# The small steps of three LayerNorms moved from VectorE to ScalarE in a decoder layer

**Trace summary.** One profiled execution on the slowest core, in us unless ns is written; L12 is line 12 of the kernel. 1 busy time (PEld: TensorE's weight loads), 2 busy tenths in 40 slices (PEclk: granted clock), 3 DMA queues, 4 the chain that ended last, 5 costly groups with the idle time before them and its releaser, 6 DMA issues. The chain is left out here.

```text
span 1880.3 us, 51463 instructions
## 1 busy us (share of the span) xinstructions
PE 1494.6 (79%) x19716; PEld 1180.1 (63%) x19716; DVE 1606.0 (85%) x2805; ACT 1290.9 (69%) x2198; POOL 917.7 (49%) x891
## 2 busy tenths in 40 slices
PE   0279999999999999999999999875898987000998
PEld 0257888888888888888888888752333432000887
DVE  6668999999999999999999999854885987788786
ACT  0047777777777778777777777754654987687575
POOL 5036777877877777877777878860000000000000
PEclk9799999999999999999999999977999999555999
DMA  3043444444444344444343444212375777674686
GB/s 98 11 116 104 131 112 126 122 115 120 128 115 132 110 121 122 121 120 119 120 124 112 122 129 119 71 50 101 124 267 198 262 272 288 241 261 169 221 314 233
DMA packets 231495, 279.17 MB, mean 148 GB/s; under 512 B 52304, under 2 KB 184672, under 8 KB 231264
## 3 DMA queue, kind: packets, MB, share of 16 engines
q1 hardware_dynamic: 231264, 276.06, 45.5%
HBM read 160.70 MB, written 108.79 MB: 143 GB/s over the span
## 5 line engine op out<-in xcount | busy, mean ns | idle before, releaser
L1008 POOL TENSOR_TENSOR self_p_lo<-self_p,self_p_hi 128x512 f16<-128x512 f32 x256 | 297.2, 1161 | 109.1 <-ACT self_p L734 108.9
L994 POOL TENSOR_TENSOR cross_u<-cross_y,cross_mx 128x480 f32<-128x480 f32 x256 | 252.9, 988 | 136.1 <-DVE cross_mx L861 135.1
L1008 POOL TENSOR_TENSOR cross_p_lo<-cross_p,cross_p_hi 120x512 f16<-120x512 f32 x256 | 297.1, 1161 | 6.5 <-ACT cross_p L734 6.5
L1061 POOL PARTITION_ALL_REDUCE stats<-stats x5 | 1.8, 357 | 458.5 <-DVE stats L1054 445.4
L1608 PE MATMUL bank<-w_down_t,o_hi 128*128 128x256 f16 x384 | 106.0, 276 | 149.2 <-DVE o_lo L1575 148.9
L732 ACT ACTIVATE self_p_hi<-bank 128x512 f16<-128x512 f32 x256 | 152.4, 595 | 84.6 <-PE bank L602 84.5
L1206 PE MATMUL bank<-x_hl,w_gu_t 128*128 128x512 f16 x384 | 150.4, 392 | 55.9 <-DVE x_hl L1319 27.3
L732 ACT ACTIVATE cross_p_hi<-bank,shift 120x512 f16<-120x512 f32 x256 | 179.2, 700 | 16.7 <-PE bank L602 16.3
L847 DVE SCALAR_TENSOR_TENSOR self_u<-bank,self_mx 128x512 f32<-128x512 f32 x256 | 177.0, 691 | 8.9
L842 DVE TENSOR_REDUCE self_mx<-bank 128x4 f32<-128x512 f32 x256 | 174.3, 681 | 9.6 <-PE bank L568 9.0
L734 ACT ACTIVATE cross_p<-bank,shift 120x512 f32<-120x512 f32 x256 | 181.2, 708 | 0.0
(11 more groups left out here) (213 smaller groups left out, 5317.1 us busy)
## 6 DMA issues: line engine op xcount, KB each, us to landing
q_stack<-q_scratch SPq DMA_DIRECT2D x192, 128.0 KB, 2.7
raw_up_scratch<-stage SPq DMA_DIRECT2D x32, 768.0 KB, 3.4
f_up_in<-raw_up_scratch SPq DMA_DIRECT2D x32, 768.0 KB, 4.3
d_up_in<-raw_up_scratch SPq DMA_DIRECT2D x26, 768.0 KB, 6.6
q_scratch<-q_t SPq DMA_DIRECT2D x64, 256.0 KB, 2.7
x_scratch<-x SPq DMA_DIRECT2D x64, 256.0 KB, 2.1
k_blk<-k_scratch SPq DMA_DIRECT2D x192, 64.0 KB, 2.7
raw_gate_scratch<-stage SPq DMA_DIRECT2D x16, 768.0 KB, 3.7
```

The source lines that it names most:

```text
L994: pool.tensor_tensor(C.u[:, r, :].rearrange("p (h n) -> p h n", h=HU), C.y[:, r, :].rearrange("p (h n) -> p h n", h=HU), C.mx[:, r, :].uns ...
L1008: pool.tensor_tensor(att_.p_lo[0:n, kk % 4, :], att_.p32[0:n, kk % 2, :], att_.p_hi[0:n, kk % 4, :], ALU.subtract).then_inc(att_.s_lo, 1)
```

**Timings so far.**

| | us |
|---|---|
| median of 3 runs | 1882.37 (1880.41 to 1884.53) |
| profiled execution, its time | 1882.14 |
| its span in the profile | 1880.3 |
| TensorE busy | 1494.6 (79%) |
| VectorE busy | 1606.0 (85%) |
| ScalarE busy | 1290.9 (69%) |
| GpSimd busy | 917.7 (49%) |

**Computes.**

```python
def _layernorm(x, axis=-1, eps=1e-05):
    m = jnp.mean(x, axis=axis, keepdims=True)
    v = jnp.var(x, axis=axis, keepdims=True)
    return (x - m) / jnp.sqrt(v + eps)
...
    x = x + _L0_attn_ref(_layernorm(x, axis=-1), ...)
    x = x + _L0_xattn_ref(ctx_1024, ctx_1024, _layernorm(x, axis=-1), mask_1x1xSxS2_fk1, ...)
    x = x + _L0_ffn_ref(_layernorm(x, axis=-1), ...)
```

**Patch.** VectorE's statistics stop after the aggregation. ScalarE adds epsilon to the variance (Identity with a bias) and negates the mean (Copy with a scale) in `small_steps`: for LN2 in slot 5 and for LN3 in slot 0 between its exponentials of self- and of cross-attention, for LN1 in slot 4 behind both. GpSimd's power waits for the sum with epsilon, and that of LN1 stands in slot 5 instead of slot 4. Two semaphores per norm take the place of one, and VectorE's counter step between the statistics and the aggregation is gone.

```diff
--- before.py
+++ after.py
@@ -188,6 +188,7 @@
         q2_stack = sb("q2_stack", [P, 2, PAIRS, SEQ], F16, att)
         half = sb("half", [P, NT], F32, att)
         shift = sb("shift", [P, 1], F32, att)
+        eps = sb("eps", [P, 1], F32, att)
         s_wload = sem("weights_loaded")
         s_pool = sem("pool_chain")
         s_const = sem("constants_ready")
@@ -238,6 +239,7 @@
                 step(pool.tensor_copy(ident_b[:, :], ident[:, :]))
                 step(pool.memset(half[:, :], -0.5))
                 step(pool.memset(shift[:, :], SHIFT))
+                step(pool.memset(eps[:, :], EPS))
                 for m, base in ((mask_b[:, 0, :], 0), (tmp_b[:, :], WIN)):
                     step(pool.memset(m, 0.0))
                     step(pool.affine_select(out=m, in_=m, compare_op=ALU.is_gt, fill=NEG,
@@ -392,17 +394,18 @@
         class Norm:
 
 
-            STEPS = 2 * NT + 2
+            STEPS = 2 * NT
 
             def __init__(self, name):
                 self.part = sb(f"{name}_bn_part", [P, NT, 6], F32, a)
-                self.mve = sb(f"{name}_mean_var_eps", [P, NT, 3], F32, a)
+                self.mv = sb(f"{name}_mean_var", [P, NT, 2], F32, a)
                 self.ve = sb(f"{name}_var_plus_eps", [P, NT], F32, a)
                 self.nm = sb(f"{name}_minus_mean", [P, NT], F32, a)
                 self.rstd = sb(f"{name}_rstd", [P, NT], F32, a)
                 self.off = sb(f"{name}_minus_mean_rstd", [P, NT], F32, a)
                 self.s_stats = sem(f"{name}_statistics_steps")
-                self.s_seen = sem(f"{name}_bn_parts_complete")
+                self.s_nm = sem(f"{name}_minus_mean_ready")
+                self.s_ve = sem(f"{name}_var_plus_eps_ready")
                 self.s_rstd = sem(f"{name}_rstd_ready")
                 self.s_off = sem(f"{name}_offset_ready")
                 self.s_done = sem(f"{name}_normalised")
@@ -425,7 +428,6 @@
         s_qstack = sem("q_stack_loaded")
         s_q2stack = sem("q2_stack_loaded")
         s_vwin = sem("v_windows_ready")
-        s_hmax = sem("h_max_ready")
 
 
 
@@ -794,8 +796,14 @@
                         last = act.activation(h_t[:, :, :], cols(bank, SEQ), ACT.Copy)
                     last.then_inc(s_hi[name], 1)
 
+                def small_steps(ln, b):
+                    act.wait_ge(ln.s_stats, ln.STEPS * (b + 1))
+                    act.activation(ln.ve[:, :], ln.mv[:, :, 1], ACT.Identity, bias=eps[:, 0:1]).then_inc(ln.s_ve, 1)
+                    act.activation(ln.nm[:, :], ln.mv[:, :, 0], ACT.Copy, scale=-1.0).then_inc(ln.s_nm, 1)
+
                 def apply_norm(ln, dst, src, b, job_name, more):
                     act.wait_ge(ln.s_rstd, b + 1)
+                    act.wait_ge(ln.s_nm, b + 1)
                     for t in range(NT):
                         act.activation(ln.off[:, t:t + 1], ln.nm[:, t:t + 1], ACT.Copy,
                                        scale=ln.rstd[:, t:t + 1]).then_inc(ln.s_off, 1)
@@ -812,7 +820,13 @@
                         for name in JOBS[k]:
                             job(it, name)
                         exps(A, it, k)
+                        if k == 5 and it.has(MID):
+                            small_steps(LN2, it.batch(MID))
+                        if k == 0 and it.has(LAST):
+                            small_steps(LN3, it.batch(LAST))
                         exps(C, it, k)
+                        if k == 4 and it.has(LOAD):
+                            small_steps(LN1, it.batch(LOAD))
                         if k == 6 and it.has(LOAD):
                             apply_norm(LN1, xn, x_in[:, it.par(LOAD), :, :], it.batch(LOAD), "P1", it.has(LOAD - 1))
                         if k == 5 and it.has(MID):
@@ -888,14 +902,8 @@
                     for t in range(NT):
                         dve.bn_stats(ln.part[:, t, :], src[:, t, :]).then_inc(ln.s_stats, 1)
                     dve.wait_ge(ln.s_stats, ln.STEPS * b + NT)
-                    dve.sem_inc(ln.s_seen, 1)
                     for t in range(NT):
-                        dve.bn_aggr(ln.mve[:, t, 0:2], ln.part[:, t, :]).then_inc(ln.s_stats, 1)
-                    dve.wait_ge(ln.s_stats, ln.STEPS * b + 2 * NT)
-                    dve.tensor_reduce(out=ln.ve[:, :], in_=ln.mve[:, :, 1:3], axis=AX.X,
-                                      op=ALU.add).then_inc(ln.s_stats, 1)
-                    dve.tensor_reduce(out=ln.nm[:, :], in_=ln.mve[:, :, 0:1], axis=AX.X, op=ALU.add,
-                                      negate=True).then_inc(ln.s_stats, 1)
+                        dve.bn_aggr(ln.mv[:, t, :], ln.part[:, t, :]).then_inc(ln.s_stats, 1)
 
                 def cols(bank, n):
                     return bank[:, 0:NC * n].rearrange("p (c t) -> p c t", c=NC)
@@ -969,8 +977,6 @@
                             dve.wait_ge(s_x[it.par(LOAD)], 16 * (it.nth(LOAD) + 1))
                             statistics(LN1, x_in[:, it.par(LOAD), :, :], b, it.has(LOAD - 1))
 
-                for ln in (LN1, LN2, LN3):
-                    dve.memset(ln.mve[:, :, 2:3], EPS)
                 dve.memset(v[0:WIN, :, 1, 0, :, :], 0.0)
                 for n in range(2):
                     dve.memset(v[:, n, 0, :, :, HD:HD + 1].rearrange("p t h d -> p (t h) d"), 1.0)
@@ -980,7 +986,7 @@
             @block.gpsimd
             def _(pool):
                 def rstd(ln, b):
-                    pool.wait_ge(ln.s_stats, ln.STEPS * (b + 1))
+                    pool.wait_ge(ln.s_ve, b + 1)
                     pool.tensor_tensor(ln.rstd[:, :], ln.ve[:, :], half[:, :], ALU.pow).then_inc(ln.s_rstd, 1)
 
                 def subtract_cross(it, k):
@@ -1017,7 +1023,7 @@
                             rstd(LN3, it.batch(LAST))
                         low_part(C, it, k)
                         subtract_cross(it, k)
-                        if k == 4 and it.has(LOAD):
+                        if k == 5 and it.has(LOAD):
                             rstd(LN1, it.batch(LOAD))
 
                 pipeline(pool, body)
```

**After the run.** The edit cost 3.5% of the run time.

The changed kernel takes 1947.15 us (median of 4 runs, 1946.22 to 1947.68) where the kernel before took 1881.39 us beside it (1880.1 to 1884.53): a ratio of 1.0346, 95% interval 1.0329 to 1.0364. It is 65.8 us slower. The profiled execution's span is 1945.5 us.

The account below looks back on a forecast made before the run. Two nearly tied chains, VectorE's and TensorE's, bound the roughly 35 us iteration; delayed low parts cost TensorE 1.8 us an iteration, 54 us over some 30 iterations, less absorbed slack: +48 us, so 1930 us, range 1890 to 1948.

Parts of the forecast that it names:

- The chain from ScalarE over GpSimd to TensorE: Slots 0 and 5: exponential, add, power, low part run in order, so TensorE's cross values start 1.4 and 0.4 us later.
- The first delay: Cross values of slot 1 start about 1.4 us later, using up TensorE's 1.66 us of slack at slot 6.
- The two delays: About 1.4 us at slot 1's cross values and 0.4 us after slot 5 add to 1.8 us an iteration.
- VectorE saves under 1 us an iteration: Two small reductions off each of three norms, at most 0.16 us each; the saving becomes idle time.
- The first norm's power one slot later: GpSimd's power for the first norm, moved one slot later, was said to have room; no size given.
- the other side: TensorE catches up within 1.66 us at slot 6; VectorE's chain sets the iteration, saving 0.6 us: 1863 us; chance of faster 0.14.
- The rival explanation: ScalarE's six added instructions an iteration delay the exponentials and all that follows; alone, above 1915 us; no chance given.

**Why the prediction was right in its direction and mis-sized two terms.**

An iteration handles one batch of the attentions in eight slots, 0 to 7. In each slot GpSimd makes the low part of the cross-attention probabilities (the float32 value less its float16 high part), and TensorE multiplies it with the values one slot later.

The main cause of the 65.8 us: in slots 0 and 5 GpSimd makes the power -0.5 that a LayerNorm scales with first, and then the low part. The change made the power wait for a sum on ScalarE, which stands there behind the slot's exponentials of self-attention. GpSimd sat idle up to 2.2 us in slot 0 and 1.95 us in slot 5, the low part came late, and TensorE waited for it 1.97 us in slot 1 and 1.25 us in slot 6. With the wait alone put into the kernel before, and VectorE's work kept, the kernel took 1950.2 us (one run). With the changed kernel's power moved behind the low part it took 1843.7 us, 2.3% faster than the kernel before beside it (0.9774, interval 0.9747 to 0.9802).

The Trainium skill states the rule behind it on its page "PSUM — Partial Sum Buffer", section "Engine vs sequencer instructions": "ScalarE/VectorE/GpSimdE queues are strict FIFO." The trace agrees: GpSimd idled 2.21 us ahead of the power while its next instruction was ready.

Point by point:

- *The chain from ScalarE over GpSimd to TensorE delays slot 1 by 1.4 us and slot 6 by 0.4 us.* The chain is right, and so is its length. From ScalarE's second self exponential to TensorE's cross values it went from 1.34 to 2.74 us in slot 0 and from 2.32 to 2.79 us in slot 5. But slot 1 grew by 1.19 us and not by 1.4, as a small wait of 0.2 us later in it went away.
- *The first delay eats the 1.66 us that TensorE waits for VectorE at slot 6.* This failed. With the waits put in and VectorE's work kept, that wait was still 1.66 us: VectorE was held up in slot 1 as well. In the changed kernel it was 0.9 us, which is VectorE's saving. Slot 5 became 0.78 us shorter by it, and the wait for the low part in slot 6 made slot 6 1.16 us longer, together 0.38 us, about the 0.4 of the forecast.
- *The two delays add up to 1.8 us an iteration.* This term was mis-sized: at the full clock the iteration grew by 1.05 us, from 35.12 to 36.17. The delays came to 1.19 and 0.38 us, and in slot 7, into which the prediction had not followed TensorE, 0.52 us were given back, most of it a wait of 0.38 us for an exponential that came in time now. With VectorE's work kept the growth was 1.19 us.
- *The time is otherwise the same per instruction.* This was assumed without being said, and it was the other miss. TensorE's granted clock fell to its lower level, 1.2 GHz, in 23 of 26 iterations and not in 6 as before, every time in slot 1, at the end of its wait of 1.97 us or up to 1.3 us after it. The matmuls of that slot's projection then stood 0.21 us apart instead of 0.11. This is 1.1 us of the 2.18 us that an iteration grew. The two misses partly cancelled: 1.8 us forecast and 2.18 us measured, 48 us against 65.8. That the total came out this near is in part luck.
- *VectorE saves under 1 us an iteration, and that becomes idle time.* The second half is right: with the wait in place, the saving was worth 0.14 us an iteration (36.31 us with VectorE's reductions, 36.17 without). The first half was a little low. From the start of the first statistics instruction to the next slot's first one it was 1.31 us before and 0.96 after, 0.35 us a norm and 1.05 an iteration. Two reductions account for 0.13 us of the 0.35; the rest are gaps, among them 0.15 us at the counter step ahead of the aggregation, where 0.03 remain.
- *The first norm's power one slot later has room.* Right: it started at 660.35 and ScalarE's use of it at 664.71. The fastest kernel of all, at 1843.7 us, has it in the same place.
- *On the other side, TensorE catches up inside its slack, and the time is 1863 us.* It didn't. The saving shows only once the low part goes first, and it is larger then: the iteration fell by 1.15 us, to 33.97.

The rival explanation, that ScalarE's added instructions cost the time, is ruled out: with them alone the kernel took 1884.6 us, 1.0003 of the time before. Shown by removal is also that the half-clock stretches hang on the waits: with both waits for the low part gone none of 26 iterations had one, with only slot 6's left 7 had. A kernel with the waits in place and the clock held was not tried, so the split of 1.05 and 1.1 us rests on comparing iterations of the two kinds in the traces. The Trainium skill's page "TensorE: Matmul & The Clock Gate", section "HAM oscillation — how this bites in real kernels", tells of the same chain, a wait that drops the clock so that the next work starts at half speed; the trace agrees, with matmuls behind the wait at 0.42 us each in 23 of 26 iterations, against 0.27 us in the other 3.

**What to carry to other kernels.**

Before a dependency is moved to another engine, look at what stands behind the waiting instruction in its queue, and at where the new producer stands in its own: the cost is the wait passed on, not the instruction moved. If something ready and urgent stands behind it, swap the two; here that turned 3.5% slower into 2.3% faster. And price a new wait of TensorE twice, once for itself and once for the clock behind it: here the second was half of the loss.

**What the runs showed of the hardware.**

The level of TensorE's clock did not go by the length of the longest wait alone. The lines of TensorE's matmuls between 400 and 1100 us show the half clock move with the waits (count, then busy us and mean ns). Before, the projection with `w` first, which TensorE ran in slot 6 behind its wait of 1.66 us for VectorE, was slow in places (298 ns on the mean, where 272 is the full clock):

```profile
L535 PE MATMUL bank<-xn_t,w 128*128 128x256 f16 x236 | 64.2, 272 | 0.0
...
L535 PE MATMUL bank<-w,xn_t 128*128 128x256 f16 x80 | 23.8, 298 | 0.0
```

After, it is the other group. It holds the projections of three slots, and one of them is slot 1's, behind the wait of 1.97 us:

```profile
L537 PE MATMUL bank<-xn_t,w 128*128 128x256 f16 x228 | 69.7, 306 | 0.0
...
L537 PE MATMUL bank<-w,xn_t 128*128 128x256 f16 x72 | 19.6, 272 | 0.0
```

A wait of 1.66 us in every iteration went with the lower level in 6 of 26 iterations, and one of 1.97 us, followed by a projection, in 23 of 26. With the low part moved ahead of the power in slot 0 only, the longest wait was 1.24 us, with one of 0.9 us 1.5 us ahead of it, and the lower level came in 7 of 26. With both moved, and a longest wait of 0.9 us between 400 and 1100 us, it never came.
